# Two attention layers in one program: in the first layer's loop the query projections go in front of the key blocks, and the exponentials of the keys move back

## The chip, the cores and the metric

The program runs on one core of a Trainium2 chip. The metric is the device time of one execution in microseconds (us); three executions of the kernel before are given, and one more that was profiled. Lower is better.

## The reference

The input is x, 64 sequences of 128 rows of 512 float32 numbers, with one condition vector of 1024 numbers per sequence. Two layers follow each other. The first is an attention in which queries and keys each get a softmax of their own (8 heads of 64), the second an ordinary one (16 heads of 32). Both then scale and shift with the condition, and project:

```python
xn = _ln(x, ln_w, ln_b)
q = xn @ Wq + bq
k = xn @ Wk + bk + (1.0 - src_mask) * -1000000.0
q = softmax(q.reshape(b, t, h, dh), axis=-1)      # within a head
k = softmax(k.reshape(b, t, h, dh), axis=1)       # over the rows of the sequence
v = ((xn @ Wv + bv) * src_mask).reshape(b, t, h, dh)
att = einsum('bnhd,bnhl->bhdl', k, v)
y = einsum('bnhd,bhdl->bnhl', q, att).reshape(b, t, d)
emb_out = (silu(emb) @ W_emb + b_emb)[:, None, :]
scale, shift = split(emb_out, 2, axis=2)
hh = _ln(y, ln2_w, ln2_b) * (1.0 + scale) + shift
x = x + silu(hh) @ W_out + b_out
```

The second layer is the same with att = softmax(q k^T) over the keys, y = att v. Only the first layer is touched here.

## The kernel before, in words

The 64 sequences are taken as 32 pairs. `layer0` writes out, for each engine (TensorE, VectorE, ScalarE, GpSimd, SyncE), one program by hand: a function `body(i, first, more, last)` for pair i. `bodies` (line 589) runs it for pair 0, then in a hardware loop for pairs 1 to 29, where i is a register, and then written out for pairs 30 and 31, where i is a Python integer. The engines meet at semaphores only; each does its instructions in the order in which they are written. A body also does the end of the pair before it (z, the gates, the output projection), so two pairs are under way at a time.

**Precision.** Each projection is three matmuls per chunk of 128: high part by high part, low part by high part, high part by low part (`project_rows` lines 544 to 546, 512 columns each; `project_features` lines 553 to 555, 256 columns each). Splitting into `_hi` and `_lo` is work of ScalarE (copies to `xT_hi`, `h_hi`) and of VectorE or GpSimd (subtractions to `xT_lo`, `h_lo`).

**TensorE, one body** (lines 1086 to 1174): wait for `xT_lo` of this pair; four key blocks of 12 matmuls, `keys(f)`, into banks 0 and 1; before block 2 a wait for `y` of the pair before, since bank 1 held a part of it; query rows of sequence 0 (12 matmuls, bank 2); `z_transposed(i - 1)`, 8 transposes of the normalized attention output (line 1065, banks 6 and 7); query rows of sequence 1 (bank 3); value rows of both sequences (24 matmuls). Ahead of the last value matmul stand the waits (lines 1128 to 1133) for `k_exp`, `q_exp`, `g` and `xn` of the next pair. Then come the transposes of the key exponentials, of the query exponentials and of the next x (line 565), which overwrite banks 0 to 3, 6 and 7; the output rows of sequence 0 of the pair before, which wait for `h_lo` (line 1070) and `v`; k^T v (line 1156); the output rows of sequence 1; and q (k^T v) (line 1170).

**VectorE, one body** (lines 906 to 948): `end_norm` (811) makes z from y and waits for `rstd_y` from GpSimd; `key_maxima` (833, 837) adds the mask to the keys and takes their maxima; `row_stats` (787 to 791) takes mean and variance of the next x, and waits for its load; `query_shift` (846, 848, 850) for sequence 0: bias, maximum, subtraction; `norm` (797) makes the next `xn`; `query_shift` for sequence 1; `end_silus` (817); the values (856), the turned keys (863), `xT_lo` (804), the residual (826), k^T v (871, 875), and y with its statistics (885 to 903).

**ScalarE, one body** (lines 1017 to 1034):

```python
key_exps(i)
query_exps(i, 0)
gates(i - 1, range(PAIR))
tanhs(i - 1, range(PAIR))
query_exps(i, 1)
h_high(i - 1)
query_T(i)
x_high(i + 1)
```

Their lines are 979, 985, 993, 1000, 985, 1005, 1010 and 970. `key_exps` waits for `k_neg` from GpSimd, `query_exps(i, b)` for the third step of `query_shift(i, b)`, `gates` for the turned z, `h_high` for `end_silus`.

**GpSimd, one body** (lines 750 to 769): `end` (699, 701: `rstd_y`; 707, 708: gains), `key_shift` (717, 719: `k_neg` from the key maxima), `norm` (699, 701: `rstd` of the next x), `low_parts` (729: `h_lo`), `residual` (735), `value_bias` (746).

**SyncE, one body** (lines 659 to 672): stores the two `x1` of the pair before, each when `end_add` has made it, waits for the stores, then waits for `k_max` and loads x of the pair after next and the key mask of the next.

Of the kernel before, what the change touches and what calls it, by code (L numbers as in the profile page):

```python
# [13 lines left out]
PAIR = 2  # L14
# [13 lines left out]
def seq(per, pair, k):  # L28

    return pair * per + k  # L30
# [536 lines left out]
    return last  # L567


def run(steps):  # L570
    last = None
    for last in steps:
        pass
    return last
# [32 lines left out]
def layer0(nc, ctx, m, s, s1, ps, T, emb, opening, second, x_d, x1_d, x_in, mask_d, B, NP, D, C, H, DH):  # L607
# [84 lines left out]
    @block.gpsimd  # L692
    def _(pool):
        start = opening["gpsimd"](pool)
        next(start)
        following = second["gpsimd"](pool)

        def inverse_root(n, var, e, to, var_eps_sem, rstd_sem, pair):
            nc.gpsimd.tensor_tensor(e[:], var[:, :, 1], eps[:], ALU.add).then_inc(var_eps_sem, 1)
            pool.wait_ge(var_eps_sem, seq(1, pair, 1))  # L700
            nc.gpsimd.tensor_tensor(to[:], e[:], neg_half[:], ALU.pow).then_inc(rstd_sem, 1)

        def end(prev):
            pool.wait_ge(s["y_var"], seq(1, prev, 1))
            inverse_root(0, mv_y, ve_y, rstd_y, s["y_var_eps"], s["y_rstd"], prev)
            pool.wait_ge(emb.s["done"], 1)
            nc.gpsimd.tensor_copy(gains[:, 0], half_gain[:, 0, :, bass.ds(prev * PAIR, PAIR)])
            nc.gpsimd.tensor_copy(gains[:, 1], half_shift[:, 0, :, bass.ds(prev * PAIR, PAIR)]).then_inc(s["gains"], 1)

        def key_shift(pair):  # L710
            if isinstance(pair, int) and pair == 0:
                pool.wait_ge(s["key_bias"], 2)
            for j in range(2):
                some = slice(2 * j, 2 * j + 2)
                bias = m.key_bias[:, some].unsqueeze(2).broadcast_to([P, 2, PAIR])
                pool.wait_ge(s["k_max"], seq(2, pair, j + 1))
                nc.gpsimd.tensor_tensor(k_top[:, some, :], k_max[:, some, :], bias, ALU.add).then_inc(s["k_top"], 1)
                pool.wait_ge(s["k_top"], seq(2, pair, j + 1))
                nc.gpsimd.tensor_tensor(k_neg[:, some, :], bias, k_top[:, some, :],  # L719
                                        ALU.subtract).then_inc(s["k_neg"], 1)  # L720

        def norm(pair):
            pool.wait_ge(s["var"], seq(1, pair, 1))
            inverse_root(1, mv, ve, rstd, s["var_eps"], s["rstd"], pair)

        def low_parts(prev):
            for b in range(PAIR):
                pool.wait_ge(s["h_hi"], seq(PAIR, prev, b + 1))
                nc.gpsimd.tensor_tensor(h_lo[:, :, b, :], hs[:, b], f32(h_hi[:, :, b, :]),  # L729
                                        ALU.subtract).then_inc(s["h_lo"], 1)  # L730

        def residual(pair, slot):
            pool.wait_ge(s["xn"], seq(PAIR, pair, PAIR))
            for b in range(PAIR):
                last = nc.gpsimd.tensor_tensor(xr[:, slot, b], xr[:, slot, b], bias_all[:, BO, :], ALU.add)
            last.then_inc(s["x_biased"], 1)

        def value_bias(pair, first):
            if first:
                pool.wait_ge(s["bias_v"], 1)  # L740
            else:
                pool.wait_ge(s["v"], seq(PAIR, pair - 1, PAIR))
            nc.gpsimd.tensor_copy(mask_now[:], mask_col[:, 0, bass.ds(pair * PAIR, PAIR)]).then_inc(s["masks"], 1)
            pool.wait_ge(s["masks"], seq(1, pair, 1))
            for b in range(PAIR):
                last = nc.gpsimd.tensor_tensor(v_bias[:, b], bias_all[:, BV, :],
                                               mask_now[:, b:b + 1].broadcast_to([P, D]), ALU.mult)
            last.then_inc(s["v_bias"], 1)

        def body(i, first, more, last):  # L750
            if not first:
                end(i - 1)
            key_shift(i)
            if not last:
                norm(i + 1)
            else:
                next(following)
            if first:
                residual(0, 0)
                value_bias(0, True)  # L760
            else:
                low_parts(i - 1)
            if not last:
                residual(i + 1, (i + 1) % RING)
                value_bias(i + 1, False)
                if first:
                    next(start)
            else:
                next(following)

        bodies(pool, NP, body)
        end(NP - 1)
        next(following)
        low_parts(NP - 1)
        emit(following)

    @block.vector
    def _(dve):
# [63 lines left out]
        def query_shift(i, b):  # L842

            q3 = q_exp[:, b].rearrange("p (h d) -> p h d", h=H)
            dve.wait_ge(s["q_ps"], seq(PAIR, i, b + 1))
            nc.vector.tensor_tensor(q_exp[:, b], ps[2 + b][:, :], bias_all[:, BQ, :], ALU.add).then_inc(s["q"], 1)
            dve.wait_ge(s["q"], seq(PAIR, i, b + 1))
            nc.vector.reduce_max(q_max[:, b], q3, AX_X).then_inc(s["q_max"], 1)
            dve.wait_ge(s["q_max"], seq(PAIR, i, b + 1))
            nc.vector.tensor_tensor(q3, q3, q_max[:, b].unsqueeze(2).broadcast_to([P, H, DH]),  # L850
                                    ALU.subtract).then_inc(s["q_less"], 1)
# [54 lines left out]
        def body(i, first, more, last):  # L906
            if not first:
                end_norm(i - 1)
            if first:
                key_maxima(i, (0,))  # L910
                next(start)
                key_maxima(i, (1,))
                next(start)
            else:
                key_maxima(i)
            if not last:
                row_stats(i + 1, (i + 1) % RING)
            else:
                next(following)
            query_shift(i, 0)  # L920
            if first:
                next(start)
            if not last:
                norm(i + 1, (i + 1) % RING)
            else:
                next(following)
            query_shift(i, 1)
            if not first:
                end_silus(i - 1)
            values(i, 0)  # L930
            values(i, 1)
            key_rows(i)
            if not last:
                x_low(i + 1)
            else:
                next(following)
            if first:
                emb.copy_rows(dve, ps[O_BANKS[0]])
            else:
                end_add(i - 1, (i - 1) % RING, 0, O_BANKS[0])  # L940
            weights_of(i)
            if first:
                emb.leave_bank(dve, ps[O_BANKS[1]])
            else:
                end_add(i - 1, (i - 1) % RING, 1, O_BANKS[1])
            outputs(i)
            if first:
                emb.gains(dve)
# [17 lines left out]
    def _(act):  # L966
# [48 lines left out]
        following = second["scalar"](act)  # L1015

        def body(i, first, more, last):
            key_exps(i)
            if last:
                next(following)  # L1020
            query_exps(i, 0)
            if not first:
# [3 lines that stand above are left out]
            if last:  # L1026
                next(following)
            if not first:
                h_high(i - 1)
            query_T(i)  # L1030
            if not last:
                x_high(i + 1)
            else:
                next(following)
# [14 lines left out]
    def _(pe):  # L1049
# [36 lines left out]
        def body(i, first, more, last):  # L1086
# [13 lines left out]
            if first:  # L1100
                keys(0)
                next(start)
                keys(2)
                next(start)
            for f in range(C):
                if first and f % 2 == 0:
                    continue
                if f == 0:
                    pe.wait_ge(emb.s["scale"], 1)
                if f == 2 and not first:  # L1110
                    pe.wait_ge(s["y"], seq(PAIR, i - 1, 1))
                keys(f)
            if first:
                next(start)
            elif isinstance(i, int):
                next(following)
            for b in range(PAIR):
                if b == 1 and first:
                    next(start)
                if b == 1 and not first:  # L1120
                    z_transposed(i - 1)
                run(project_rows(nc, w_hi, w_lo, Q, xT_hi, xT_lo, b, ps[2 + b], C)).then_inc(s["q_ps"], 1)
            if first:
                next(start)
            run(project_rows(nc, w_hi, w_lo, V, xT_hi, xT_lo, 0, ps[4], C)).then_inc(s["v_ps"], 1)
# [882 lines left out]
```

## Time and profile before

| | |
|---|---|
| median of 3 runs | 2022.38 us (2020.29 to 2022.92) |
| the profiled execution | 2023.43 us, of which the profile's span is 2021.5 us |
| mean granted TensorE clock | 0.997 |
| busy: TensorE matmul, its weight loads, VectorE, ScalarE, GpSimd | 99%, 85%, 68%, 57%, 29% of the span |
| DMA | 90.55 MB, mean 45 GB/s |

In the page, PE is TensorE's matmuls, PEld its weight loads (which run beside the matmuls), DVE VectorE, ACT ScalarE, POOL GpSimd, SP SyncE. The end of a matmul is modelled, so where matmuls follow each other the distance between two starts tells the pace, not the length. The chain that ended last gives PE 95% of the span, DVE 2%, ACT 1%. The first layer's body takes the stretch up to some 935 us, the second layer the rest.

### The profile page before, as it was taken

Reading aid. Unit: us, or ns where it says so; the run is one execution under the profiler, and the core shown is the slowest. Engines: PE = TensorE matmul, PEld = TensorE weight load, DVE = VectorE, ACT = ScalarE, POOL = GpSimd, SP = SyncE. Lnnn points to the kernel's source line nnn. Section 1 sums busy time; section 2 is a strip of 40 time slices with the busy share of each in tenths; the row PEclk is TensorE's granted clock in tenths of the full one; section 3 lists DMA queues with packets and bytes.
Section 4 is the critical chain, followed back from the end, with each engine's and each line's share of the span. In section 5 each row is a group of like instructions: output and inputs, shape, how many; then the busy total and the mean of one; then the engine's idle time right before and its main releaser. Section 6 shows DMA issues by size and latency. Waiting matters only on the chain.

```text
span 2021.5 us, 52452 instructions
## 1 busy us (share of the span) xinstructions
PE 1994.3 (99%) x19377; PEld 1722.5 (85%) x19377; DVE 1383.8 (68%) x3505; ACT 1152.8 (57%) x3806; POOL 596.3 (29%) x985
## 2 busy tenths in 40 slices
PE   7999999999999999999999999999999999999998
PEld 5888888888888888888888888888888888888886
DVE  6777777777777777776666666656565666666665
ACT  4333443334433344344777777777777777777775
POOL 3333333333333333335122222222222222222220
PEclk9999999999999999999999999999999999999999
DMA  6311111111111111113101010101010101011000
GB/s 228 118 47 35 40 42 47 47 37 39 42 47 47 37 38 42 47 47 107 39 24 42 21 42 26 37 26 37 26 37 26 37 26 37 30 33 42 21 32 22
DMA packets 54856, 90.55 MB, mean 45 GB/s; under 512 B 4333, under 2 KB 17257, under 8 KB 54825
## 3 DMA queue, kind: packets, MB, share of 16 engines
q1 hardware_dynamic: 54640, 90.06, 13.2%
q8 instruction: 20, 0.33, 0.1%
q10 hardware_dynamic: 184, 0.07, 0.0%
q14 instruction: 12, 0.09, 0.0%
HBM read 56.46 MB, written 33.65 MB: 45 GB/s over the span
## 4 chain that ended last, share of the span: by engine, by line
PE 95%; DVE 2%; ACT 1%; DMA 0%; issue 0%; POOL 0%; ACTq 0%; SPq 0%; POOLq 0%; DVEq 0%
PE bank L544 16%; PE bank L546 14%; PE bank L545 14%; PE bank L553 10%; PE bank L554 9%; PE bank L555 9%; PE bank L565 7%; PE bank L1831 3%; PE bank L1806 3%; PE bank L1170 3%; PE bank L1156 2%; PE bank L1763 2%; PE bank L1800 1%; PE bank L1065 1%; PE bank L1841 1%; ACT heads L1618 1%
## 5 line engine op out<-in xcount | busy, mean ns | idle before, releaser
L553 PE MATMUL bank<-xT_hi,w_hi 128*128 128x256 f32 x1536 | 449.6, 293 | 0.7 <-DVE v L524 0.6
L554 PE MATMUL bank<-xT_lo,w_hi 128*128 128x256 f32 x1536 | 439.3, 286 | 0.0
L555 PE MATMUL bank<-xT_hi,w_lo 128*128 128x256 f32 x1536 | 436.5, 284 | 0.0
L1618 ACT ACTIVATE heads<-bank,top 128x128 f32<-128x128 f32 x1024 | 361.0, 405 | 88.0 <-DVE top L1401 87.9
L979 ACT ACTIVATE heads<-heads,k_neg 128x128 f32<-128x128 f32 x256 | 79.3, 391 | 447.3 <-POOL k_neg L719 447.3
L544 PE MATMUL bank<-w_hi,xT_hi 128*128 128x512 f32 x768 | 307.6, 401 | 4.1 <-DVE bias_all L390 4.1
L553 PEld LDWEIGHTS bank<-xT_hi,w_hi 128*128 128x128 f32 x1536 | 293.5, 191 | 11.1 <-issue 4.6
L546 PE MATMUL bank<-w_lo,xT_hi 128*128 128x512 f32 x768 | 301.1, 392 | 0.0
L545 PE MATMUL bank<-w_hi,xT_lo 128*128 128x512 f32 x768 | 300.9, 392 | 0.0
L554 PEld LDWEIGHTS bank<-xT_lo,w_hi 128*128 128x128 f32 x1536 | 293.9, 191 | 0.2 <-issue 0.2
L555 PEld LDWEIGHTS bank<-xT_hi,w_lo 128*128 128x128 f32 x1536 | 293.7, 191 | 0.0
L1401 DVE TENSOR_REDUCE top<-bank 128x4 f32<-128x512 f32 x256 | 162.6, 677 | 167.8 <-PE bank L1806 167.8
L1618 ACT ACTIVATION_READ_ACCUMULATOR heads<-bank,top 128x1 f32 x1024 | 250.0, 244 | 0.0
L544 PE MATMUL bank<-w_hi,h_hi 128*128 128x512 f32 x512 | 217.9, 426 | 3.3 <-DVE h_lo L1454 2.2
L545 PE MATMUL bank<-w_hi,h_lo 128*128 128x512 f32 x512 | 208.7, 408 | 0.0
L546 PE MATMUL bank<-w_lo,h_hi 128*128 128x512 f32 x512 | 206.9, 404 | 0.0
L544 PEld LDWEIGHTS bank<-w_hi,xT_hi 128*128 128x128 f32 x768 | 145.1, 189 | 34.7 <-DVE bias_all L390 4.5
L546 PEld LDWEIGHTS bank<-w_lo,xT_hi 128*128 128x128 f32 x768 | 144.8, 189 | 31.8 <-issue 0.3
L545 PEld LDWEIGHTS bank<-w_hi,xT_lo 128*128 128x128 f32 x768 | 145.2, 189 | 28.1 <-issue 0.2
L729 POOL TENSOR_TENSOR h_lo<-ends,h_hi 128x512 fp32r<-128x512 f32 x64 | 80.7, 1283 | 208.8 <-ACT h_hi L1005 208.8
L1626 ACT ACTIVATE heads<-bank 128x512 f32<-128x512 f32 x248 | 133.9, 601 | 0.8 <-PE bank L565 0.8
L544 PEld LDWEIGHTS bank<-w_hi,h_hi 128*128 128x128 f32 x512 | 96.7, 189 | 38.8 <-issue 12.4
(202 smaller groups left out, 3739.9 us busy)
## 6 DMA issues: line engine op xcount, KB each, us to landing
xr<-in_x SPq DMA_DIRECT2D x32, 512.0 KB, 3.5
x_between_layers<-ends SPq DMA_DIRECT2D x64, 256.0 KB, 2.0
xr<-x_between_layers SPq DMA_DIRECT2D x32, 512.0 KB, 4.1
out<-ends SPq DMA_DIRECT2D x64, 256.0 KB, 2.1
key_mask<-mask_parts SPq DMA_DIRECT2D x32, 128.0 KB, 3.3
store<-in_L_cond_W_emb SPq DMA_DIRECT2D x4, 1024.0 KB, 10.5
store<-in_L_cond_emb_w SPq DMA_DIRECT2D x3, 1024.0 KB, 8.2
mask_rows<-mask_parts SPq DMA_DIRECT2D x128, 2.0 KB
```

What stands on the lines that cost most here:

```text
L544: yield nc.tensor.matmul(bank[:, :], a_hi[:, c, b, :], w_hi[:, m, c, :], start=(c == 0), stop=False)
L545: yield nc.tensor.matmul(bank[:, :], a_lo[:, c, b, :], w_hi[:, m, c, :], start=False, stop=False)
L546: yield nc.tensor.matmul(bank[:, :], a_hi[:, c, b, :], w_lo[:, m, c, :], start=False, stop=(c == C - 1))
L553: yield nc.tensor.matmul(dst, w_hi[:, m, c, fs], a_hi[:, c], start=(first and c == 0), stop=False)
L554: yield nc.tensor.matmul(dst, w_hi[:, m, c, fs], a_lo[:, c], start=False, stop=False)
L555: yield nc.tensor.matmul(dst, w_lo[:, m, c, fs], a_hi[:, c], start=False, stop=(last and c == C - 1))
L565: last = nc.tensor.transpose(banks[r][:, half * n:half * n + half], src[rows, :], ident[rows, rows], tile_position=(half * r, 0))
L729: nc.gpsimd.tensor_tensor(h_lo[:, :, b, :], hs[:, b], f32(h_hi[:, :, b, :]), ALU.subtract).then_inc(s["h_lo"], 1)
L979: last = nc.scalar.activation(k_exp[:, c, b, :], k_exp[:, c, b, :], ACT.Exp, bias=k_neg[:, c, b:b + 1])
L1401: nc.vector.tensor_reduce(top[:, b, C * a:C * a + C], ps[a][:, :].rearrange("p (c t) -> p c t", c=C), AX_X, ALU.max, negate=True).then_inc ...
L1618: last = nc.scalar.activation(prob[:, a, c, :], ps[a][:, c * P:(c + 1) * P], ACT.Exp, bias=top[:, b, h:h + 1], accum_out=total[:, b, h:h + 1])
L1626: nc.scalar.activation(prob_T[:, first:first + 2, :, HALF * r:HALF * r + HALF], ps[a][:, :].rearrange("p (n c t) -> p n c t", n=2, c=C), A ...
```

## The change: what it does

In the hardware loop (pairs 1 to 29) the order of four engines changes; pairs 0, 30 and 31 keep theirs, since `queries_first` is true only where the pair is a register. No instruction of computation is added or taken away.

```diff
+def queries_first(pair):
+    return not isinstance(pair, int)
...
 # gpsimd
         def body(i, first, more, last):
             if not first:
                 end(i - 1)
-            key_shift(i)
+            if not queries_first(i):
+                key_shift(i)
             if not last:
                 norm(i + 1)
             else:
                 next(following)
+            if queries_first(i):
+                key_shift(i)
...
 # vector
-            else:
+            elif not queries_first(i):
                 key_maxima(i)
             if not last:
                 row_stats(i + 1, (i + 1) % RING)
...
             query_shift(i, 1)
+            if queries_first(i):
+                key_maxima(i)
             if not first:
                 end_silus(i - 1)
...
 # scalar
         def body(i, first, more, last):
+            if queries_first(i):
+                query_exps(i, 0)
+                query_exps(i, 1)
+                gates(i - 1, range(PAIR))
+                tanhs(i - 1, range(PAIR))
+                key_exps(i)
+                h_high(i - 1)
+                query_T(i)
+                x_high(i + 1)
+                return
             key_exps(i)
...
 # tensor
+            def queries(b):
+                run(project_rows(nc, w_hi, w_lo, Q, xT_hi, xT_lo, b, ps[2 + b], C)).then_inc(s["q_ps"], 1)
+
+            if queries_first(i):
+                queries(0)
+                queries(1)
             for f in range(C):
...
                 if f == 2 and not first:
                     pe.wait_ge(s["y"], seq(PAIR, i - 1, 1))
+                if f == 2 and queries_first(i):
+                    z_transposed(i - 1)
                 keys(f)
...
             for b in range(PAIR):
+                if queries_first(i):
+                    continue
...
-                run(project_rows(nc, w_hi, w_lo, Q, xT_hi, xT_lo, b, ps[2 + b], C)).then_inc(s["q_ps"], 1)
+                queries(b)
```

**The order on ScalarE**, the head of the loop's body. `heads<-heads,k_neg` are the key exponentials, `heads<-heads` those of one sequence's queries, `gates` the gates and their tanh. Before:

```order
L979 ACTIVATE heads<-heads,k_neg 128x128 x4
L976 REGISTER_ALU
L979 ACTIVATE heads<-heads,k_neg 128x128 x4
L985 ACTIVATE heads<-heads 128x512
L991 ISA
L993 ACTIVATE gates<-bank,gains 128x128 x4
L991 REGISTER_ALU
L993 ACTIVATE gates<-bank,gains 128x128 x4
L1000 ACTIVATE gates<-gates 128x512 x2
L985 ACTIVATE heads<-heads 128x512
L1005 ACTIVATE h_hi<-ends 128x4x128 x2
```

and now (the line numbers have moved by 6 to 31):

```order
L996 ACTIVATE heads<-heads 128x512
L995 REGISTER_ALU
L996 ACTIVATE heads<-heads 128x512
L1002 ISA
L1004 ACTIVATE gates<-bank,gains 128x128 x4
L1002 REGISTER_ALU
L1004 ACTIVATE gates<-bank,gains 128x128 x4
L1011 ACTIVATE gates<-gates 128x512 x2
L990 ACTIVATE heads<-heads,k_neg 128x128 x8
L1016 ACTIVATE h_hi<-ends 128x4x128 x2
```

The eight key exponentials went from the first place to the place behind the tanh and ahead of `h_hi`; the second query exponential went ahead of the gates.

**The order on VectorE**, the head of the loop's body. Before:

```order
L811 TENSOR_SCALAR z<-z,mv_y,rstd_y 128x512 x2
L831 ISA
L832 ISA
L833 COPY keys_seen<-eps 128x1
L837 ISA heads,k_max<-bank,key_mask 128x128
L837 ISA k_max 128x1
L837 ISA heads,k_max<-bank,key_mask 128x128
```

and now:

```order
L820 TENSOR_SCALAR z<-z,mv_y,rstd_y 128x512 x2
L794 ISA
L796 ISA
L796 BN_STATS stats<-xr 128x6
L796 ISA
L796 BN_STATS stats<-xr 128x6
L797 ISA
L798 COPY seen<-eps 128x1
L800 BN_AGGR mv<-stats 128x2 x2
L854 ISA
L855 TENSOR_TENSOR heads<-bank,bias_all 128x512
L857 TENSOR_REDUCE q_max<-heads 128x8
```

Behind z stand now the statistics of the next x instead of the key maxima, whose rows (`keys_seen` and the eight of line 837, now 846) follow after the second `query_shift`.

**The order on TensorE**, around the transposes of z. Before, they stood between the two blocks of query rows:

```order
L544 MATMUL bank<-w_hi,xT_hi 128x512
L545 MATMUL bank<-w_hi,xT_lo 128x512
L546 MATMUL bank<-w_lo,xT_hi 128x512
L1065 MATMUL bank<-ident,z 128x128 [waits l0_z]
L1065 MATMUL bank<-ident,z 128x128 x3
L1063 REGISTER_ALU
L1065 MATMUL bank<-ident,z 128x128 [waits l0_z]
L1065 MATMUL bank<-ident,z 128x128 x3
L544 MATMUL bank<-w_hi,xT_hi 128x512
L545 MATMUL bank<-w_hi,xT_lo 128x512
L546 MATMUL bank<-w_lo,xT_hi 128x512
```

and now between key blocks 1 and 2:

```order
L553 MATMUL bank<-xT_hi,w_hi 128x256
L554 MATMUL bank<-xT_lo,w_hi 128x256
L555 MATMUL bank<-xT_hi,w_lo 128x256
L1138 ISA
L1086 MATMUL bank<-ident,z 128x128 [waits l0_z,l0_y]
L1086 MATMUL bank<-ident,z 128x128 x3
L1084 REGISTER_ALU
L1086 MATMUL bank<-ident,z 128x128 [waits l0_z]
L1086 MATMUL bank<-ident,z 128x128 x3
L553 MATMUL bank<-xT_hi,w_hi 128x256
L554 MATMUL bank<-xT_lo,w_hi 128x256
```

The loop's body begins with the 24 matmuls of the query rows; what stands behind the projections, the waits ahead of the last value matmul included, is as it was.

## Rows read from the trace of the kernel before

**Rows 1.** The page, part 1: busy time, share of the span and instructions.
```profile
PE 1994.3 (99%) x19377; PEld 1722.5 (85%) x19377; DVE 1383.8 (68%) x3505; ACT 1152.8 (57%) x3806; POOL 596.3 (29%) x985
```

**Rows 2.** Timeline of PE, one body: start us, us, then idle before in brackets.
```profile
204.50 0.40 PE L544 MATMUL bank<-w_hi,xT_hi 128*128 128x512 f32 x1
...
207.25 1.03 PE L1065 MATMUL bank<-ident,z 128*128 128x128 f32 x8
208.04 0.48 PE L544 MATMUL bank<-w_hi,xT_hi 128*128 128x512 f32 x1
...
216.40 1.21 PE L565 MATMUL bank<-ident,heads 64*128 64x64 f32 x32
218.04 0.50 PE L544 MATMUL bank<-w_hi,h_hi 128*128 128x512 f32 x1
...
226.73 0.36 PE L553 MATMUL bank<-xT_hi,w_hi 128*128 128x256 f32 x1
```

**Rows 3.** Timeline of PEld (weight loads), the same body: the last value matmul.
```profile
215.86 0.19 PEld L546 LDWEIGHTS bank<-w_lo,xT_hi 128*128 128x128 f32 x1
```

**Rows 4.** Timeline of DVE, the same body.
```profile
203.18 1.00 DVE L811 TENSOR_SCALAR z<-z,mv_y,rstd_y 128x512 f32<-128x512 f32 x2 [1.09 <-POOL rstd_y L701]
204.66 0.15 DVE L833 COPY keys_seen<-eps 128x1 f32<-128x1 f32 x1 [0.47 <-PE bank L555]
...
206.49 1.28 DVE L787 BATCH_NORM_STATS2 stats<-xr 128x6 f32 x2
...
212.52 0.69 DVE L850 TENSOR_TENSOR heads<-heads,q_max 128x512 f32<-128x512 f32 x1
```

**Rows 5.** Timeline of ACT, the same body.
```profile
206.26 2.46 ACT L979 ACTIVATE heads<-heads,k_neg 128x128 f32<-128x128 f32 x8 [14.60 <-POOL k_neg L719]
210.16 0.63 ACT L985 ACTIVATE heads<-heads 128x512 f32<-128x512 f32 x1 [1.44 <-DVE heads L850]
210.70 2.90 ACT L993 ACTIVATE gates<-bank,gains 128x128 f32<-128x128 f32 x8
213.46 1.19 ACT L1000 ACTIVATE gates<-gates 128x512 f32<-128x512 f32 x2
214.50 0.66 ACT L985 ACTIVATE heads<-heads 128x512 f32<-128x512 f32 x1
215.03 1.18 ACT L1005 ACTIVATE h_hi<-ends 128x512 fp32r<-128x512 f32 x2
```

**Rows 6.** Timeline of POOL, the same body: the low part of h.
```profile
215.76 1.29 POOL L729 TENSOR_TENSOR h_lo<-ends,h_hi 128x512 fp32r<-128x512 f32 x1 [6.61 <-ACT h_hi L1005]
```

**Rows 7.** The tile xr, 200 to 870 us: loads of x, first and last start, landing.
```profile
L25 SPq DMA_DIRECT2D xr<-in_x x24: 407/408/408, 200.6 to 846.0; - x24
...
DMA to landing us min/median/max: 3.2/3.5/3.7
```

**Rows 8.** Timelines of ACT, PEld and PE in the body of pair 31.
```profile
924.24 0.63 ACT L985 ACTIVATE heads<-heads 128x512 f32<-128x512 f32 x1 [1.36 <-DVE heads L850]
...
924.94 0.19 PEld L546 LDWEIGHTS bank<-w_lo,xT_hi 128*128 128x128 f32 x1 [0.35 <-issue]
925.37 1.07 PEld L565 LDWEIGHTS bank<-ident,heads 64*128 64x128 f32 x32 [0.24 <-issue]
...
928.68 0.47 PE L544 MATMUL bank<-w_hi,h_hi 128*128 128x512 f32 x1 [1.08 <-POOL h_lo L729]
```

**Rows 9.** Timelines of DVE and PE in the body of pair 1, the first of the loop.
```profile
63.81 1.00 DVE L811 TENSOR_SCALAR z<-z,mv_y,rstd_y 128x512 f32<-128x512 f32 x2
...
64.20 0.40 PE L544 MATMUL bank<-w_hi,xT_hi 128*128 128x512 f32 x1
```

**Rows 10.** PE near the end, and stretches: us, busy of each engine, PEclk, DMA, GB/s.
```profile
2007.02 0.66 PE L1763 MATMUL bank<-ident,z 128*128 128x128 f32 x4 [2.71 <-DVE z L1445]
...
928.00:930.00 2.00, 1.32 (x6) 1.12 (x7) 0.79 (x2) 2.00 (x5) 2.00 (x3) 1.00 0.00 0
2009.00:2015.00 6.00, 5.11 (x12) 4.08 (x13) 2.13 (x4) 1.26 (x2) 0.00 (x0) 0.50 0.00 0
```

## The prediction, made blind

> **What bounds the kernel now.** I read the page's busy shares first, then the timeline of one body of the loop engine by engine, then the places in the program where TensorE did have to wait. TensorE's matmuls are busy 99% of the span [rows 1]. That alone could hide stretched instructions, so the distance between starts matters. In the body shown, the eight transposes of z begin at 207.25, the next query matmul at 208.04, and the transposes behind the last value matmul at 216.40 [rows 2]: 36 matmuls of 512 columns in 8.36 us, 0.232 each, with no idle time in brackets. The 48 key matmuls before 204.50 take 5.83 us, if the body's start is put one period before 226.73 [rows 2]. The period comes from the loads of x, one per body: 24 starts from 200.6 to 846.0 are 23 periods of 28.06 us [rows 7], so this body starts at 198.67. TensorE sets the period, and no wait of its own adds to it. The other engines run ahead of it by small margins, and these margins are what the change moves. In brief: an order can gain almost nothing here, but it can lose.
>
> The margins before. ScalarE's second query exponential starts at 214.50 and ends at 215.16 [rows 5]; the last value matmul, which waits for it, loads its weights at 215.86 [rows 3], 0.70 later. h_hi starts at 215.03 [rows 5], GpSimd takes it up at 215.76 and needs 1.29 for the first half, to 217.05 [rows 6]; the output rows that wait for it start at 218.04 [rows 2], 0.99 later. The key exponentials were done at 208.72 (206.26 + 2.46) [rows 5], 7 us ahead of the same wait.
>
> **The change, engine by engine.** I keep the clock of the body shown (start 198.67).
>
> TensorE: the same matmuls and transposes. The 24 query matmuls end at 204.24 (24 times 0.232), key blocks 0 and 1 at 207.16 (half of 5.83 more), so z is turned from 207.16 instead of 207.25. z begins to be made at 203.18 and is ready at 204.18 [rows 4]: that new wait in front of key blocks 2 and 3 costs nothing, cover 3 us. y is older than z. The changes of matmul shape are as many as before, I set them at 0. An end for a gain: the step from transposes to a query matmul and the one onto the body's first matmul could each lose the excess of a first matmul's 0.48 over the usual 0.40 [rows 2], 0.08, twice, over 29 bodies 4.6 us. The last key block ends at 210.9 (0.79 for z, 2.92 for the blocks).
>
> VectorE: behind z (204.18) it waited until 204.66 and then did the maxima until 206.49 [rows 4]. Now the statistics of x follow at once, 2.31 earlier. They need x: the load starts at 200.6 and lands 3.5 later, at most 3.7 [rows 7], so at 204.1 to 204.3; that takes at most 0.12 of the 2.31. The chain from the statistics to the end of the second query's subtraction is unchanged. It ended at 213.21 (212.52 + 0.69) [rows 4] and now ends at 210.90. Its matmuls ended at 204.24, so nothing else holds it. Then come the maxima, 1.83 long, of blocks that are complete at 210.9: VectorE is done with them at 212.7, and the silus behind them wait for the tanh anyway.
>
> GpSimd: `norm` is two small operations that now stand ahead of the wait for the maxima; they get their input 2.31 earlier, too. `key_shift` follows the maxima, and is done by about 213.3 if it takes what it did (maxima end at 206.49, the whole of it less than 0.6 us more, since the exponentials that start at 206.26 run through without a break) [rows 4, 5]. SyncE: the load of x waits for the maxima in the program, and these move from 206.49 to 212.7, but it also stands behind the two stores of x1, and starts at 200.6 of the next body [rows 7]. Cost 0, cover some 14 us. No DMA is added.
>
> ScalarE is where it goes wrong. The second query exponential starts at 210.93 (210.90 and the 0.03 from one engine to the other that the first one shows). From there everything is in ScalarE's own order, and each step is taken from start to start [rows 5]: exponential to gates 0.54, gates to tanh 2.76, tanh to the next 1.04, so the key exponentials start at 215.27 and end at 217.73, 2.46 later. Their own input was ready at 213.3; they stand behind gates and tanh for 2 us. Before, they filled an idle stretch: ScalarE had stood still for 14.60 us in front of them [rows 5]. Now that stretch is wasted, and 2.46 us more stand in the busy part between the query exponentials and the wait of TensorE.
>
> What a late exponential costs TensorE is shown in the body of pair 31, where the second query exponential ended at 924.87: the weights of the last value matmul were loaded at 924.94, 0.07 later, and those of the transposes at 925.37, 0.43 behind [rows 8]. So the transposes start at 217.73 + 0.07 + 0.43 = 218.23 instead of 216.40. **That is 1.83 us per body.** All that follows hangs on TensorE: values, turned keys, k^T v, y, its statistics, z of the next body. The delay is not made good, since TensorE has no slack.
>
> The second wait, for h_lo: h_hi now follows the key exponentials. It starts at 217.60 (0.13 before the written end of the instruction ahead, as 215.03 stands to 215.16 [rows 5]), GpSimd at 218.33 (0.73 later [rows 5, 6]), and the first half is there at 219.62. The output rows are due at 218.04 + 1.83 = 219.87. Cover 0.25 us: just hidden. That the order on ScalarE ahead of h_hi can reach TensorE, the body of pair 31 shows: a weight split stands there, and TensorE stood still for 1.08 us until GpSimd's h_lo [rows 8].
>
> The loop has 29 bodies: 29 times 1.83 = 53.1. The first of them starts its VectorE chain later. There z begins 0.39 before the first query matmul of the old order (63.81 against 64.20) [rows 9], in the body shown 1.32 before (203.18 against 204.50) [rows 2, 4]: 0.93 more, once. Pairs 0, 30 and 31 cost nothing. **Sum: 54.0 us**, 2.7%. Against the profiled execution (2023.43) that is 2077.5; the median of the runs shown is 2022.38, 1.05 lower, so my number is 2076.4.
>
> Bounds for the unseen: that the ScalarE chain closes up a little (0.3 of its 6.8 us) gives 1.53 per body, 2022.38 + 44.4 + 0.5 = 2067. That x lands late by 0.12 and the h_lo wait does bite for another 0.2 gives 2.15, 2022.38 + 62.4 + 1.2 = 2086. I take the middle since each of its steps has its own row.
>
> [...] The trace says TensorE has no room: 0.232 per matmul, no idle. [...]
>
> **Rivals.** (1) TensorE catches up: the weight loads are busy only 85% [rows 1], so behind the wait it runs faster, and the time stays at 2022. For it: that share alone. Against: 36 matmuls in 8.36 us at a level pace, with no wait among them to catch up from. (2) Faster: ScalarE's chain closes up by 1.9 us, so that the wait is met, and the two changes of shape lose their 0.08. It decides from the point where the key exponentials end before 215.8. Price -4.6: 2018. Against: every start-to-start step in the chain is a full instruction's work. [...] (4) The h_lo wait becomes the longer one, by over 0.3: 29 times 2.2 or more, 2087 to 2095. For it: cover of only 0.25. (5) The new order does not reach the loop, because the pair were an integer there. Excluded: the order of the built program has it.
>
> **Chances.** Forecast 0.86; rival 1 0.03; rival 2 0.03; rival 3 0.03; rival 4 0.05. What a measurement of this kernel can tell from no change is about 0.2%, 4 us. So faster 0.03, same 0.03, slower 0.94. The range is 2066 to 2088, the bounds with 1 us at each end for the spread of the runs, and leaves out rivals 1 to 3 and most of 4, with some 0.05 of the forecast's own error, under 2 in 10.
>
> **What would show it.** Right: in bodies 2 to 29 a period of 29.9; on ScalarE the key exponentials start right behind the tanh without idle time; TensorE idle for some 1.7 us in front of the last value matmul (line 546) or the transposes (565), released by ScalarE's exponentials; ScalarE's long idle stretch ends at `heads` of VectorE, not at `k_neg`; the second layer as before; clock 1.00. Wrong step by step: TensorE idle in front of the first z transpose (z late after all), VectorE idle in front of its `stats` (x late), TensorE idle in front of line 544 with h_hi (rival 4), or PEclk under 1.0 in the first 900 us (rival 3). The forecast as a whole falls if TensorE shows no idle time in front of line 546 or 565.

## The result and the profile after

| | before | after |
|---|---|---|
| median | 2022.39 us (2020.29 to 2022.92, 4 runs) | 2098.86 us (2096.52 to 2101.15, 4 runs) |
| span of the profiled execution | 2021.5 us | 2096.8 us |
| mean granted TensorE clock | 0.997 | 0.986 |

The ratio is 1.0381, 95% interval 1.0368 to 1.0394: 3.8% slower, 76.5 us. The forecast was 54.0 slower with a range up to 2088. The direction and the place were right, the size was not: 22 us are missing.

The page after, part 1, the clock by fortieths, and the chain that ended last (line numbers after the change are 6 to 31 higher):

```profile
PE 2019.1 (96%) x19377; PEld 1738.9 (83%) x19377; DVE 1382.2 (66%) x3505; ACT 1148.1 (55%) x3806; POOL 595.3 (28%) x985
...
PEclk9999999999999999999999999999999999999999
...
PE 68%; DVE 14%; ACT 9%; issue 4%; DMA 3%; POOL 1%; DVEq 0%; SPq 0%; ACTq 0%; POOLq 0%
```

TensorE's busy share fell from 99% [rows 1] to 96%, and its part of the chain from 95% to 68%; ScalarE and VectorE are on the chain now. The clock by fortieths reads 9 in every slice, as before: a slice is 52 us long, and what matters here is shorter.

The timeline of ScalarE in one body of the loop (start us, us, then idle before and its end):

```profile
408.54 0.63 ACT L996 ACTIVATE heads<-heads 128x512 f32<-128x512 f32 x1 [16.50 <-DVE heads L859]
411.50 0.63 ACT L996 ACTIVATE heads<-heads 128x512 f32<-128x512 f32 x1 [2.33 <-DVE heads L859]
412.04 2.89 ACT L1004 ACTIVATE gates<-bank,gains 128x128 f32<-128x128 f32 x8
414.78 1.19 ACT L1011 ACTIVATE gates<-gates 128x512 f32<-128x512 f32 x2
415.82 2.46 ACT L990 ACTIVATE heads<-heads,k_neg 128x128 f32<-128x128 f32 x8
418.16 1.16 ACT L1016 ACTIVATE h_hi<-ends 128x512 fp32r<-128x512 f32 x2
```

This is [rows 5] in the new order. 16.50 us idle in front of the first query exponential, 2.33 in front of the second; from there on no pause. From start to start 0.54, 2.74 and 1.04: the chain of the forecast, and the key exponentials (line 990) end at 418.28. VectorE in the same body, to be held against [rows 4]:

```profile
403.57 1.01 DVE L820 TENSOR_SCALAR z<-z,mv_y,rstd_y 128x512 f32<-128x512 f32 x2 [1.09 <-POOL rstd_y L707]
404.85 1.29 DVE L796 BATCH_NORM_STATS2 stats<-xr 128x6 f32 x2 [0.27 <-DMA xr<-in_x]
...
410.77 0.69 DVE L859 TENSOR_TENSOR heads<-heads,q_max 128x512 f32<-128x512 f32 x1
411.38 0.15 DVE L842 COPY keys_seen<-eps 128x1 f32<-128x1 f32 x1
```

The statistics (796) follow on z at once, but for 0.27 us in which x was late; the maxima (842) come behind the second subtraction (859). TensorE in the same body, against [rows 2]:

```profile
407.50 1.03 PE L1086 MATMUL bank<-ident,z 128*128 128x128 f32 x8
...
416.26 0.39 PE L545 MATMUL bank<-w_hi,xT_lo 128*128 128x512 f32 x1
418.42 0.49 PE L546 MATMUL bank<-w_lo,xT_hi 128*128 128x512 f32 x1 [1.78 <-ACT heads L990]
418.84 1.21 PE L565 MATMUL bank<-ident,heads 64*128 64x64 f32 x32
...
420.48 0.50 PE L544 MATMUL bank<-w_hi,h_hi 128*128 128x512 f32 x1
```

z is turned without a wait (407.50). Then TensorE stands still for 1.78 us in front of the last value matmul, until ScalarE's key exponentials. The output rows at 420.48 follow the transposes as closely as they did before: the wait for h_lo does not show. What TensorE waits for in the whole loop (in total, times, longest):

```profile
PE bank L546 <- ACT heads L990: 50.0, 29, 3.2
```

29 times, once per body, and for nothing else. So every step is there that the forecast laid out. What is more are bodies that take longer than the waits explain. Of the 28 distances from one such wait to the next, 16 are 29.7 to 30.3 us, and 12 are 31.1 to 32.3. Two such waits and the matmuls behind the second:

```profile
478.50 0.49 PE L546 MATMUL bank<-w_lo,xT_hi 128*128 128x512 f32 x1 [1.99 <-ACT heads L990]
...
538.30 0.50 PE L546 MATMUL bank<-w_lo,xT_hi 128*128 128x512 f32 x1 [1.65 <-ACT heads L990]
...
541.42 0.63 PE L545 MATMUL bank<-w_hi,h_lo 128*128 128x512 f32 x1
```

Behind the wait at 538.30 the output matmuls are 0.63 long instead of 0.40, and stand 0.43 apart instead of 0.23. The same stretches by their granted clock, the last number but two:

```profile
478.00:481.00 3.00, 2.50 (x51) 2.15 (x52) 1.89 (x3) 2.23 (x6) 2.04 (x2) 1.00 0.00 0
481.00:484.00 3.00, 3.00 (x26) 2.22 (x26) 1.50 (x4) 1.24 (x3) 3.00 (x4) 1.00 0.00 0
537.00:540.00 3.00, 1.70 (x37) 1.46 (x39) 1.40 (x3) 2.20 (x6) 1.24 (x2) 0.94 0.00 0
540.00:543.00 3.00, 3.00 (x23) 2.50 (x20) 2.15 (x4) 2.07 (x4) 3.00 (x4) 0.50 0.00 0
```

Behind the wait at 478.50 the granted clock stayed at 1.00, behind that at 538.30 it was 0.50 until 543. In stretches of 2 us over the loop this happens 13 times in the 29 bodies, 44 us at a granted clock of 0.50 in all. What one such fall costs can be read from the waits: take from each of the 28 distances the idle time at its end. The 16 without a fall leave 28.34 to 28.35 us, the 12 with a fall 29.71 to 29.85. So a fall goes with 1.4 to 1.5 us more, and the 13 with about 19 us. A body without a fall takes its idle time and 0.29 us on top of the 28.06 of before.

The rest of the missing time is in the waits themselves. They are 50.0 us; the forecast's 1.83 per body less the 0.29, and its 0.93 for the first body, make 45.6. So 54.0, 4.4 more of waiting and 19 for the clock are 77, within 1 us of what was measured. That the clock is the cause of the longer bodies is tested below by the runs with idle products.

The waits are not equally long because x is late in some bodies. Two bodies, each with VectorE's statistics of x and the wait of TensorE that follows 14 us later:

```profile
222.27 1.29 DVE L796 BATCH_NORM_STATS2 stats<-xr 128x6 f32 x2 [0.47 <-DMA xr<-in_x]
235.84 0.77 PE L546 MATMUL bank<-w_lo,xT_hi 128*128 128x512 f32 x1 [1.97 <-ACT heads L990]
...
374.74 1.28 DVE L796 BATCH_NORM_STATS2 stats<-xr 128x6 f32 x2
388.30 0.49 PE L546 MATMUL bank<-w_lo,xT_hi 128*128 128x512 f32 x1 [1.40 <-ACT heads L990]
```

In 11 bodies the statistics start within 0.07 us of z's end, and TensorE then idles 1.40 to 1.57 us. In 17 they wait 0.12 to 0.97 us for x, and TensorE idles 1.63 to 2.48. The first body stands apart with 3.19. The clock fell in the first body, in 12 of the 17 with x late, and in none of the 11. In the runs with one and with two idle products below, the one fall behind the first body also stood in a body with x late, by 0.69 and 0.74 us.

### The profile page after: what moved, and what is told of

It reads as the page before. It is cut to its first block, busy times and chain, and to the rows that moved or that the text cites. A ratio compares the mean times of both kernels' runs of the same rounds, so it can differ in the third digit from the quotient of the medians.

```text
span 2096.8 us, 52481 instructions
## 1 busy us (share of the span) xinstructions
PE 2019.1 (96%) x19377; PEld 1738.9 (83%) x19377; DVE 1382.2 (66%) x3505; ACT 1148.1 (55%) x3806; POOL 595.3 (28%) x985
## 4 chain that ended last, share of the span: by engine, by line
PE 68%; DVE 14%; ACT 9%; issue 4%; DMA 3%; POOL 1%; DVEq 0%; SPq 0%; ACTq 0%; POOLq 0%
PE bank L544 10%; PE bank L546 10%; PE bank L545 9%; PE bank L565 7%; PE bank L553 6%; PE bank L554 6%; PE bank L555 6%; ACT gates L1004 4%; PE bank L1862 3%; ACT heads L990 3%; PE bank L1837 3%; DVE q_max L857 2%; DMA xr<-in_x 2%; DVE heads L855 2%; DVE z L901 2%
## 5 line engine op out<-in xcount | busy, mean ns | idle before, releaser
L996 ACT ACTIVATE heads<-heads 128x512 f32<-128x512 f32 x64 | 40.5, 633 | 571.4 <-DVE heads L859 571.4
L544 PE MATMUL bank<-w_hi,h_hi 128*128 128x512 f32 x512 | 222.6, 435 | 3.3 <-DVE h_lo L1485 2.2
```

The lines of the kernel that those rows point to most:

```text
L544: yield nc.tensor.matmul(bank[:, :], a_hi[:, c, b, :], w_hi[:, m, c, :], start=(c == 0), stop=False)
```

## The experiments

Each was timed with the kernel before beside it, on two chips: gates first, 8 and 4 idle products and ScalarE's new order on one, where the kernel before had a median of 2021.34; the other four on another, where it had 2021.60. The change was timed beside 2022.39, so medians of different groups compare to about 1 us.

### Gates and tanh in front of the second query exponential

One line moves on ScalarE; all else is the changed kernel.

```diff
                 query_exps(i, 0)
-                query_exps(i, 1)
                 gates(i - 1, range(PAIR))
                 tanhs(i - 1, range(PAIR))
+                query_exps(i, 1)
                 key_exps(i)
```

> The changed kernel, but on ScalarE gates and tanh stand ahead of the second query exponential, and the key exponentials still behind all of them; the other three engines keep the new order. Theory (ScalarE's wait for the second query's subtraction, ahead of 3.8 us of gates and tanh, made the exponentials late): in the body shown of the changed kernel the gates would start at 409.08, the second query exponential at 412.88, the key exponentials at 413.42 and end at 415.88, before the last value matmul is due at 416.26. TensorE does not stand still, the period is 28.1 to 28.2 us, granted clock 0.997: 2022 to 2027 us. Rival (TensorE's new order or the late key maxima cost by themselves): 2050 us or more, with idle time in front of the last value matmul or of z.

Measured: 2022.50 us median (2020.46 to 2025.66, 10 runs), ratio to before 1.0005 (0.9995 to 1.0015), clock 0.996. All 76 us are gone. ScalarE in one body:

```profile
404.66 0.63 ACT L996 ACTIVATE heads<-heads 128x512 f32<-128x512 f32 x1 [16.11 <-DVE heads L859]
405.20 2.88 ACT L1004 ACTIVATE gates<-bank,gains 128x128 f32<-128x128 f32 x8
407.93 1.19 ACT L1011 ACTIVATE gates<-gates 128x512 f32<-128x512 f32 x2
408.98 0.66 ACT L996 ACTIVATE heads<-heads 128x512 f32<-128x512 f32 x1
409.50 2.48 ACT L990 ACTIVATE heads<-heads,k_neg 128x128 f32<-128x128 f32 x8
```

The 2.33 us in front of the second query exponential are filled by the gates (1004), which needed only z. The two exponentials and the key exponentials then follow without a pause. And TensorE's waits in the loop:

```profile
PE bank L546 <- ACT heads L990: 0.7, 1, 0.7
```

One wait of 0.7 us in all 29 bodies, instead of 29 with 50.0 us. So with the other orders as they are, neither TensorE's new order nor the late key maxima cost anything; what costs is that ScalarE waits for the second query ahead of work that is ready. The sum of small gains that an order could bring (4.6 us, rival 2) is not there either: the interval reaches from 1 us faster to 3 us slower.

### Idle products in TensorE's idle time

Before the value rows of sequence 1, in the loop only, n products into bank 5, which the value rows overwrite:

```diff
+            if queries_first(i):
+                for n in range(8):
+                    nc.tensor.matmul(ps[5][:, :], xT_hi[:, n % C, 1, :], w_hi[:, V, n % C, :], start=True, stop=True)
             value_steps = project_rows(nc, w_hi, w_lo, V, xT_hi, xT_lo, 1, ps[5], C)
```

> The changed kernel with 8 idle products of 512 columns into bank 5 ahead of the value rows of sequence 1, in the loop only (1.8 us of TensorE; they are overwritten, so nothing is left out). They fill the time in which TensorE stood still. [...] Rival (something else than the clock lengthens the bodies of 31.5 us): 2099 us or more.

> As the one with 8, with 4 products: half of TensorE's idle time stays, 0.5 to 1.1 us per body instead of 1.4 to 2.0. If the length of the idle time decides whether the clock falls: 2075 to 2080 us and clock 0.997. If any idle time will do: 2099 us. Between them if part of the bodies fall.

> The changed kernel with 2 idle products per body, which leave 0.95 to 1.55 us of idle time. In the changed kernel the clock fell only in bodies with 1.63 us of idle time or more. If the length decides: 2075 to 2080 us, clock 0.997. If any idle time over 0.9 us can do it: 2083 us or more.

> The changed kernel with 1 idle product per body, which leaves 1.2 to 1.75 us of idle time. If the length decides, a few bodies still fall: 2077 to 2088 us, clock 0.993 to 0.997. If it doesn't, as the changed kernel: 2095 us or more.

| idle products per body | idle time in front of line 546 | clock fell in the loop | clock | median, us | ratio to before |
|---|---|---|---|---|---|
| 0 (the change) | 1.40 to 3.19 | 13 times, 44 us | 0.986 | 2098.86 | 1.0381 (1.0368 to 1.0394) |
| 1 | 1.16 to 2.93 | 2 times, 7 us | 0.996 | 2079.67 | 1.0287 (1.0270 to 1.0304) |
| 2 | 0.93 to 2.72 | 1 time, 3 us | 0.996 | 2078.25 | 1.0282 (1.0265 to 1.0300) |
| 4 | 0.48 to 2.28 | 1 time, 3 us | 0.997 | 2076.86 | 1.0276 (1.0259 to 1.0293) |
| 8 | in 3 bodies only: 1.38, 0.21, 0.16 | never | 0.998 | 2079.68 | 1.0290 (1.0273 to 1.0307) |

All four medians lie within what was expected if the clock is the cause and the length of the idle time decides (2075 to 2080 us with 8 products). TensorE does more work and the kernel is 19 to 22 us faster than the change: the bodies of 31.1 to 32.3 us are gone but for those with a fall, and so the clock was their cause. Only the value rows of sequence 1 start later; what stands behind the wait begins when the key exponentials end, as in the change. The 8 products take 1.82 us (403.65 to 405.47 in one body), about as long as the wait and the 0.29 behind it. They leave almost no idle time and win nothing over 4. Two waits of the kernel with one product:

```profile
409.90 0.56 PE L546 MATMUL bank<-w_lo,xT_hi 128*128 128x512 f32 x1 [1.94 <-ACT heads L990]
...
229.93 0.50 PE L546 MATMUL bank<-w_lo,xT_hi 128*128 128x512 f32 x1 [1.32 <-ACT heads L990]
```

The clock fell behind the first (1.94 us), not behind the second (1.32). In the change the 13 falls stood behind idle times of 1.63 us and more, and none behind 1.40 to 1.57. But 1.99, 1.82, 1.78, 1.74 and 1.72 left it alone there, and so did 2.01 with one product and 2.72 in the first body with two: length is not all of it. A product also adds work in front of the idle time while it shortens it; these runs can't tell the two apart.

With four products the loads of x, one per body, show the period without falls:

```profile
L25 SPq DMA_DIRECT2D xr<-in_x x24: 407/408/408, 210.9 to 898.7; - x24
```

23 periods from 210.9 to 898.7 are 29.90 us each. The forecast's 28.06 + 1.83 is 29.89. (That it agrees to 0.01 is luck: the period holds waits for x of up to 0.53 us in some bodies, which the forecast hadn't.)

### ScalarE's new order alone

The kernel before, with only this:

```diff
         def body(i, first, more, last):
+            if not isinstance(i, int):
+                query_exps(i, 0)
+                query_exps(i, 1)
+                gates(i - 1, range(PAIR))
+                tanhs(i - 1, range(PAIR))
+                key_exps(i)
+                h_high(i - 1)
+                query_T(i)
+                x_high(i + 1)
+                return
             key_exps(i)
```

> The kernel before with only ScalarE's order of the change in the loop. Theory: the second query's subtraction ends at 213.21 there, 2.31 later than in my forecast, so the key exponentials end at 213.24 + 0.54 + 2.76 + 1.04 + 2.46 = 220.04 and TensorE is 4.2 us late per body: 2022 + 122 = 2144 us at full clock, and some 50 more if each such gap costs 1.7 us of clock: 2144 to 2195 us. Rival (ScalarE's order costs what it does in the changed kernel, whatever VectorE does): 2077 to 2100 us.

Measured: 2197.78 us (2197.74 to 2197.82, 2 runs), ratio 1.0872 (1.0850 to 1.0893), clock 0.960. ScalarE and TensorE in one body:

```profile
210.52 0.63 ACT L985 ACTIVATE heads<-heads 128x512 f32<-128x512 f32 x1 [2.58 <-DVE heads L850]
211.06 2.88 ACT L993 ACTIVATE gates<-bank,gains 128x128 f32<-128x128 f32 x8
213.80 1.18 ACT L1000 ACTIVATE gates<-gates 128x512 f32<-128x512 f32 x2
214.84 2.47 ACT L979 ACTIVATE heads<-heads,k_neg 128x128 f32<-128x128 f32 x8
```

```profile
217.45 0.79 PE L546 MATMUL bank<-w_lo,xT_hi 128*128 128x512 f32 x1 [3.92 <-ACT heads L979]
```

The same chain, and 3.92 us of idle time on TensorE instead of 1.78. VectorE's order is what saved the other 2.1 us: 2.31 less the waits for x. By the chain alone it would be 2144; 54 us are left for the clock, which fell in all 29 bodies, for 3.4 or 6.8 us. The distances less the idle time are 29.78 to 30.67 here, against the 28.35 of the change's bodies without a fall: 1.4 to 2.3 us each, which makes up the 54. The sum is 3 us over the upper end of what was expected, 2195.

### The other way round: ScalarE's old order in the changed kernel

```diff
-            if queries_first(i):
-                query_exps(i, 0)
-                query_exps(i, 1)
-                gates(i - 1, range(PAIR))
-                tanhs(i - 1, range(PAIR))
-                key_exps(i)
...
-                return
             key_exps(i)
```

> The changed kernel with ScalarE's order of before in the loop (key exponentials first). Theory (each engine's order has to fit the others; the key maxima come late now): k_neg is there at 412.96 in the body shown of the changed kernel, the key exponentials end at 415.42, gates and tanh end by 419.7, the second query exponential at 420.3. TensorE is due at 416.26: 4.1 us late per body, 2022 + 119 = 2141 us at full clock, and with the clock falling in nearly every body, as with ScalarE's order alone, some 54 more: 2185 to 2200 us. Rival (ScalarE's new order is what costs): 2022 to 2030 us.

Measured: 2192.42 us (2191.89 to 2192.95, 2 runs), ratio 1.0846 (1.0824 to 1.0867), clock 0.959.

```profile
410.00 2.45 ACT L990 ACTIVATE heads<-heads,k_neg 128x128 f32<-128x128 f32 x8 [21.40 <-POOL k_neg L725]
412.35 0.62 ACT L996 ACTIVATE heads<-heads 128x512 f32<-128x512 f32 x1
412.87 2.87 ACT L1004 ACTIVATE gates<-bank,gains 128x128 f32<-128x128 f32 x8
415.62 1.17 ACT L1011 ACTIVATE gates<-gates 128x512 f32<-128x512 f32 x2
416.65 0.65 ACT L996 ACTIVATE heads<-heads 128x512 f32<-128x512 f32 x1
```

The key exponentials are first again, but their maxima come late: ScalarE idles 21.40 us, and the query exponential, gates and tanh follow behind them. TensorE idles 3.45 to 5.23 us per body, the clock fell in 28 of 29, and the time lies in the expected range. The old order fits the old VectorE, and is worse with the new one than the new order is.

### TensorE's order alone

The changed kernel with the orders of before on GpSimd, VectorE and ScalarE.

```diff
-            if not queries_first(i):
-                key_shift(i)
+            key_shift(i)
...
-            elif not queries_first(i):
+            else:
                 key_maxima(i)
...
-            if queries_first(i):
-                key_maxima(i)
...
-            if queries_first(i):
-                query_exps(i, 0)
-                query_exps(i, 1)
...
```

> Only TensorE's order of the change in the loop (queries, key blocks, z between them); the other three as before. Theory: VectorE stands still for the first key maxima until 207.2 and for the second until 210.9, its second query subtraction ends near 218.5 instead of 213.2, and gates, tanh and second query exponential end near 220.4, TensorE 4.7 us late per body: 2022 + 136 = 2158 us, and with the clock some 50 more, 2205 to 2220 us. Rival (TensorE's order is harmless by itself): under 2030 us.

Measured: 2206.17 us (2206.03 to 2206.31, 2 runs), ratio 1.0914 (1.0892 to 1.0935), clock 0.970. VectorE in one body:

```profile
411.98 0.15 DVE L839 COPY keys_seen<-eps 128x1 f32<-128x1 f32 x1 [3.13 <-PE bank L555]
...
415.73 0.15 DVE L839 COPY keys_seen<-eps 128x1 f32<-128x1 f32 x1 [2.75 <-PE bank L555]
```

3.13 and 2.75 us in front of the two halves of the maxima, for key blocks that TensorE now does later. TensorE waits 4.6 us per body, and the clock fell in all 29; the time lies in the expected range. So the other engines' orders had to follow, as they did; ScalarE's alone was set one place wrong.

## Why the prediction was wrong

**What bounds the kernel, the small margins: right.** TensorE had no slack. In the change every body without a fall takes its idle time plus 28.34 to 28.35 us, whatever the idle time was (1.40 to 1.99): a delay comes out one to one in the period.

**TensorE's part at 0: right.** z was never waited for, and the gates-first kernel has TensorE's new order at the time of before, 2022.50 against 2021.34.

**VectorE 2.31 us earlier: right. x at most 0.12 late: too small.** The statistics waited for x, 13 times in the loop by more than 0.15 us (total, times, longest):

```profile
DVE stats L796 <- DMA xr<-in_x: 4.6, 13, 1.0
```

The landing between 200 and 900 us took up to 3.9, not the 3.7 of [rows 7]:

```profile
DMA to landing us min/median/max: 3.2/3.5/3.9
```

The longest wait, in the second body, lies before that stretch: the load started at 94.91 and the statistics at 99.26. The forecast took the 3.5 as if every body had it, and its 0.12 as a bound. In the sum this is 4 us. It weighs more than that, since all falls of the clock but the first stood in bodies with x late. This is read from the trace; no run moved the load of x, so it isn't shown that an earlier load would have kept the clock up.

**The first body: 0.93 more was too small.** TensorE idled 3.19 us there, against 1.40 to 1.57 where x was not late. Why is open.

**ScalarE's chain: right.** 0.54, 2.76, 1.04, 2.46 were forecast; 0.54, 2.74, 1.04, 2.46 were measured. From its end to the weights of the value matmul it took 0.14 (418.28 to 418.42), not the 0.07 of pair 31. With 4 products, where the clock fell only once, the whole is 55.5 us over the kernel before; the forecast was 54.0.

**The h_lo wait just hidden: right.** It appears nowhere in the loop. Rival 4 falls.

**The clock: this is the step that failed.** The forecast set the granted clock at 1.00. Rival 3 was the clock that falls in each of the 29 bodies as it did from 2009 to 2015, 6 us at 0.50 [rows 10], 3 us lost each time; it was held at a chance of 0.03 and a price of 87 us, as all or nothing. The forecast argued from one body whose 1.08 us of idle time left the clock alone, while the waits to come were 1.8, between that and the 2.71 that was followed by a fall [rows 10]. The one idle time between the two in that trace, 2.22 us at 2009.89, ends inside the stretch that was already at 0.50, so the case was open, not nearly excluded. And the case that came was neither: the clock fell in 13 of 29 bodies, each time for 3.4 us, not the 6 us of the stretch near the end, so that a fall cost 1.4 to 1.5 us and not 3. That is 19 us where the sum has nothing. 54.0, these 19 and 4.4 us of longer waits are 77; 76.5 was measured. The range should have held a share of bodies, up to 29 times 1.4 to 3 us on top of 54: its upper end belonged well above 2100.

**Rivals 3 and 1.** Rival 3 came true in a share of the bodies: the clock fell behind pauses of 1.63 us and more, in 13 of 29 bodies, and each fall cost about half of rival 3's price. Rival 1, that TensorE catches up behind the wait because its weight loads are busy only 85% [rows 1], did not come: those 15% were no room, since nothing of the idle time was made good. A body without a fall took its idle time and 28.34 to 28.35 us, against 28.06 before.

## What to carry to other kernels

Where one engine sets the time and the others run ahead by under a microsecond, an order is judged by one question per engine: what stands in it behind a wait that does not need that wait? Here 3.8 us of gates and tanh stood behind the second query's exponential, and moving one line gave all of 76 us back. Price a new idle time on TensorE twice, as the time itself and as the clock that may fall behind it (here 1.4 to 1.5 us in 13 of 29 bodies), and if the trace has no idle time of that length, put the second price on a share of the bodies rather than on all or none. And where an order moves a reader of a load up to the moment at which the load lands, take the spread of the landing into the sum, not its median (here 3.2 to 3.9 us, median 3.5).

## What was not expected of the hardware

A single product of 512 columns, 0.23 us in front of an idle time of about 1.6, took 13 falls of the clock down to 2, and 19 us off the kernel: TensorE with more to do was faster. Why idle times of equal length had different ends stays open (1.99 us at 478.50 without a fall, 1.65 at 538.30 with one); the runs here vary only the number of idle products. After 7 of the first 12 falls the next idle time was a short one (1.40 to 1.57 us), and none of the short ones was followed by a fall. That may be why falls seldom came in two bodies running; it was read, not tested.

No version here beats the kernel before: its TensorE is busy for 99% of the span [rows 1] and waits in no body of the loop, so an order can only keep its time. The one with the gates in front ties with it.
